# Seam between edge accumulation and the first graph layer: order and queues of the last stores and the first loads

## Chip, cores and metric

The kernel runs on one core of one Trainium2 chip. The metric is the device time of one execution in microseconds (us), as the median of several runs.

## What is computed

A graph network with four blocks, each a residual followed by a layer norm, on N = 3125 nodes with D = 96 features and E = 103125 edges (each edge in both directions, and one loop for each node), sorted by destination:

```python
edge_index = jnp.stack([src, dst])
x = _layernorm(x + _L0_gnn_ref(x, L0_gnn_weight, L0_gnn_bias, src, dst))   # one mean-like aggregation, matmul
x = _layernorm(x + _L1_gnn_ref(x, edge_index, edge_weight, W1, b1, W2, b2, W3, b3))  # three weighted GCN layers
x = _layernorm(x + _L2_gnn_ref(x, edge_index, ...))                        # two GCN layers with graph norm
x = _layernorm(x + _L3_gnn_ref(x, edge_index, edge_attr_96, ...))          # attention over the edges
```

The first block is the one next to the change:

```python
ci = jnp.clip(out_deg, 1.0, None) ** (-0.5)
cj = jnp.clip(in_deg, 1.0, None) ** (-0.5)
agg = segment_sum(feat[src] * ci[src, None], dst, N) * cj[:, None]
h = jnp.where(in_deg[:, None] > 0, agg, feat)
out = h @ weight + bias
```

## The kernel before

The work is done in four phases, one after the other, with a barrier of all engines between two of them: `examine_edges` prepares the edge lists, `add_edges` builds two dense adjacency matrices, `graph_layers` multiplies with them six times, `attention_windowed` gathers over the edges.

**`add_edges`.** The matrices are built in 25 blocks (NT = 25) of 125 destination lanes. One holds counts of edges (stored in bf16 to `c_blocks`, 800 KB a block), the other sums of edge weights (f32, to `w_blocks`, 1562.5 KB a block). Both are accumulated in one SBUF tensor, `strip`, a ring of four block slots, by one-hot matmuls on PE and additions on DVE (L786). When a block is finished (`finish`, semaphore `block_done`), SP stores its weights straight from `strip`, in rows of 500 bytes, 25 for each partition (L600, in the loop over blocks). ACT converts its counts to bf16 in five pieces (`convert`, L658, semaphore `converted`) into the tile `counts`, and SP stores that with 6400 bytes for each partition (L602). `convert` of a block first waits until the store of the block before it has landed, since there is one `counts` tile. Behind the loop SP waits for all earlier stores and then issues the two stores of the last block, weights (L609) and counts (L611), both with the semaphore `last_stored`. ACT converts the last block when all accumulation is over, in five pieces one behind the other.

**`graph_layers`.** Six passes over the 25 blocks, 150 jobs j, each 25 matmuls into one of two PSUM tiles `acc` (`main(j, t)`, t = 0 to 24): pass 0 and passes 4 and 5 with counts (L1239, tiles `c_tab`), passes 1 to 3 with weights (L1228, tiles `w_tab`). PE takes the jobs in their order, and inside job j it does the small matmuls of job j - 1: `turned(j - 1)`, a transpose of `h`, ahead of t = 9, and `product(j - 1)`, the layer's weight, ahead of t = 17. The first `product` waits for the semaphore `loaded`, that is for all 20 small loads (weights, biases, columns). Between job 0 and job 1 PE sums the counts of each node's incoming edges from the tile `crow` (L1256, 25 matmuls), inside job 2, behind t = 3, the weights of each node from the tile `wrow` (L1261, 50 matmuls in f32). DVE makes `cj` from the first sums, and `h` of every job from `cj`, so `turned(0)` stands behind `cj`. Before it makes `cj`, DVE waits for `last_stored` as well.

All transfers of this phase are issued by SP, in this order: `load(0)`, that is `c_tab[0]` (L1014), the part of `crow` that lies in the first 24 blocks (L1022), `load(1)`, 20 small loads (L1025 to L1032), then the wait for `last_stored`, the last column of `crow` (L1034), `wrow` (L1035), and `load(2)` to `load(149)`, of which each waits for the job that used its tile last. There are four `c_tab` tiles and four `w_tab` tiles. GpSimd issues no transfer here; its first work is at the end of the phase. The tiles `feat`, `g` and `wrow` lie in memory that `strip` has held.

Of the kernel before, what the change touches and what calls it, by code (L numbers as in the profile page):

```python
# [23 lines left out]
P = 128  # L24
HALF_P = P // 2
N = 3125
D = 96
# [3 lines left out]
NT = -(-N // P)  # L31
# [19 lines left out]
LANES = N // NT  # L51
SLOTS_B = 4
# [464 lines left out]
            nc.vector.tensor_copy(agg[0:D + 2, HALF:N], acc[0:D + 2, HALF:N])  # L517


def add_edges(nc, key, dst_f, ring_col, in_reach, parts, hi_f, strip, x_lanes, ident, ci, x, w_blocks, c_blocks, last_stored):  # L520

# [4 lines left out]
    with ctx:  # L526
        mem = Phase(nc, ctx, "add_edges")
        counts = mem.sb("counts", [P, NT, P], BF16)
# [42 lines left out]
        odeg_ps = mem.sem("odeg_ps")  # L571
        odeg_ready = mem.sem("odeg_ready")
        osd_ready = mem.sem("osd_ready")
        block = ctx.enter_context(nc.Block())
        LAST_ROUND = NT
        BY_ACT = G // 2
# [12 lines left out]
        def slot(q):  # L589
            return slice((q % SLOTS_B) * LANES, (q % SLOTS_B + 1) * LANES)  # L590
# [4 lines left out]
        @block.sync  # L595
        def _(sp):
            sp.dma_start(x[0:LANES], x_lanes).then_inc(x_loaded, 16)
            for b in range(NT - 1):
                sp.wait_ge(block_done, b + 1)
                sp.dma_start(w_blocks[b].rearrange("p (t c) -> p t c", c=LANES), strip[:, 1, :, slot(b)]).then_inc(weights_stored[b % SLOTS_B], 16)  # L600
                sp.wait_ge(converted, b + 1)
                sp.dma_start(c_blocks[b], counts[:].rearrange("p t c -> p (t c)")).then_inc(counts_stored, 16)  # L602
            for q in range(SLOTS_B):
                sp.wait_ge(weights_stored[q], 16 * -(-(NT - 1 - q) // SLOTS_B))
            sp.wait_ge(counts_stored, 16 * (NT - 1))
            sp.wait_ge(x_loaded, 16)
            b = NT - 1
            sp.wait_ge(block_done, b + 1)
            sp.dma_start(w_blocks[b].rearrange("p (t c) -> p t c", c=LANES), strip[:, 1, :, slot(b)]).then_inc(last_stored, 16)  # L609
            sp.wait_ge(converted, b + 1)  # L610
            sp.dma_start(c_blocks[b], counts[:].rearrange("p t c -> p (t c)")).then_inc(last_stored, 16)  # L611

        @block.gpsimd
        def _(pool):
# [22 lines left out]
        def _(act):  # L637
# [38 lines left out]
            rounds(act, body, 3)  # L676
            act.wait_ge(odeg_ready, 1)
            nc.scalar.activation(ci[:], ci[:], ACT.Sqrt).then_inc(osd_ready, 1)
            for n in range(5):
                convert(LAST_ROUND + 1, n)  # L680

        @block.tensor
# [42 lines left out]
        def _(dve):  # L725
# [132 lines left out]
            fold(LAST_ROUND + 1)  # L858
            dve.wait_ge(folded, (LAST_ROUND - 1) // SLOTS_B + 1)
            finish(LAST_ROUND + 1)  # L860
            dve.wait_ge(osd_ready, 1)
            nc.vector.reciprocal(ci[:], ci[:])


def graph_layers(nc, w_blocks, c_blocks, weights, rows, columns, kvq_w, kvq_b, kv_dram, q3_dram, ident, ci, x, eps, last_stored):

# [3 lines left out]
    PASSES = 6  # L870
# [6 lines left out]
    with ctx:  # L877
# [98 lines left out]
        mem.sems.append(last_stored)  # L976
        block = ctx.enter_context(nc.Block())
        L = LANES
        xT = w_tab[3][:].rearrange("p t c -> p (t c)")
# [25 lines left out]
        def _(sp):  # L1005
# [14 lines left out]

            load(0)
            sp.dma_start(crow[:, 0:NT - 1, :], c_rows[:, 0:NT - 1, :]).then_inc(crow_loaded, 16)  # L1022
            load(1)
            for k in range(PASSES):
                sp.dma_start(wsb[k][0:D], weights[k]).then_inc(loaded, 16)  # L1025
            sp.dma_start(wsb[0][D:D + 1], rows[0].unsqueeze(0)).then_inc(loaded, 16)
            for k in range(1, 4):
                sp.dma_start(bias_row[k][:], rows[k].partition_broadcast(P)).then_inc(loaded, 16)
            for k in range(8):
                sp.dma_start(cols[:, k:k + 1], columns[k].unsqueeze(1)).then_inc(loaded, 16)  # L1030
            sp.dma_start(wkvq[0:D, :], kvq_w).then_inc(loaded, 16)
            sp.dma_start(wkvq[D:D + 1, :], kvq_b).then_inc(loaded, 16)  # L1032
            sp.wait_ge(last_stored, 32)
            sp.dma_start(crow[:, NT - 1, :], c_rows[:, NT - 1, :]).then_inc(crow_loaded, 16)  # L1034
            sp.dma_start(wrow[:], w_blocks[:, L + 1, :].rearrange("b (t c) -> t b c", c=L)).then_inc(wrow_loaded, 16)  # L1035
            for j in range(2, JOBS):
                load(j)
# [12 lines left out]

        @block.gpsimd
        def _(pool):

            for c in range(CHUNKS):
                hi = PB * (c + 1)
                pool.wait_ge(kvq_read[0], (hi + 1) // 2)
                pool.wait_ge(kvq_read[1], hi // 2)
                whole, left = kvq(c)[:, :, 2 * D:D3], rest[0][0:L]
                if c > 0:
                    pool.wait_ge(q3_ready, c)  # L1060
                nc.gpsimd.tensor_copy(g3[0:L, chunk(c), 0:D], whole).then_inc(q_high, 1)  # L1061
# [259 lines left out]
        def _(dve):  # L1321
# [37 lines left out]
                    split_on(c - 1)  # L1359
            split_on(CHUNKS - 1)  # L1360
            dve.wait_ge(in_ps, 1)
            dve.wait_ge(last_stored, 32)
            nc.vector.tensor_scalar(pos[0:L], deg[0][0:L, 0:NT], 0.0, None, ALU.is_gt)
            nc.vector.tensor_scalar(no_in[0:L], deg[0][0:L, 0:NT], 0.0, None, ALU.is_le)
            nc.vector.memset(cj[:], 1.0)
# [1494 lines left out]
def build(nc, a):  # L2860
# [16 lines left out]
    with (  # L2877
# [20 lines left out]
                      in_reach, is_sorted, parts, hi_f, ring_col, strip, ident, eps)  # L2898
        in_order = nc.values_load(is_sorted[0:1, 0:1], min_val=0, max_val=1)
        with nc.If(in_order == 1):  # L2900
            last_stored = nc.alloc_semaphore("last_stored")
            add_edges(nc, key, dst_f, ring_col, in_reach, parts, hi_f, strip, a["x_lanes"], ident, ci, x, w_blocks, c_blocks, last_stored)
            until_added.close()
            graph_layers(nc, w_blocks, c_blocks,
                         [a[k] for k in ("L0_gnn_weight", "L1_gnn_W1", "L1_gnn_W2", "L1_gnn_W3", "L2_gnn_W1", "L2_gnn_W2")],
                         [a[k] for k in ("L0_gnn_bias", "L1_gnn_b1", "L1_gnn_b2", "L1_gnn_b3")], columns, a["kvq_w"], a["kvq_b"],
                         kv_dram, q3_dram, ident, ci, x, eps, last_stored)
# [61 lines left out]
```

## Time and profile before

| | us |
|---|---|
| median of 3 runs | 2436.9 |
| lowest and highest of the runs | 2435.78 and 2440.53 |
| time of the profiled execution | 2435.84 |
| its span, first to last instruction | 2433.9 |
| mean granted TensorE clock | 0.758 |
| PE busy | 1989.0 (82% of the span) |
| DVE busy | 1383.3 (57%) |
| ACT busy | 999.7 (41%) |
| POOL busy | 949.2 (39%) |

The profiled execution lies 1.94 us above its span and 1.06 us below the median of the runs. `add_edges` ends at about 568 us after the start of the span, pass 0 of `graph_layers` goes from there to 695 us, its passes 1 to 3 to 1115 us, the attention starts at 1388 us. All times in the text are counted from the start of the span of this execution.

### The profile page before, as it was taken

The page shows a single profiled execution, that of the slowest core. Times are in us where ns is not written, and L with a number is a line of the kernel's source. Part 1 is how long each engine was busy: PE and PEld are TensorE (multiplying, and loading weights), DVE is VectorE, ACT ScalarE, POOL GpSimd, SP SyncE. Part 2 cuts the span into 40 slices and gives each one's busy share as a digit, 9 for nine tenths or more (in the row PEclk, how much of TensorE's full clock was granted, in tenths as well). Part 3 has the DMA queues.
Part 4 walks back from the last instruction along what each step waited for, and adds up shares of the span by engine and source line. Part 5 has one row for each costly group of instructions (what it writes and reads, how often), then busy time and mean ns, then how long its engine had stood idle before and what let it go on. Part 6 is the DMA issues. An engine that isn't in the chain of part 4 may idle for free. (4 is left out here: it accounts for less than half of the span.)

```text
span 2433.9 us, 49929 instructions
## 1 busy us (share of the span) xinstructions
PE 1989.0 (82%) x14794; PEld 1725.3 (71%) x14795; DVE 1383.3 (57%) x3295; ACT 999.7 (41%) x2671; POOL 949.2 (39%) x942
## 2 busy tenths in 40 slices
PE   7888888884999999999897487777777777777775
PEld 3666666663799999998675276767676767676765
DVE  5999999995431111343223355565656565656564
ACT  4788888884210000111212243434343434343432
POOL 3123222320000000000000377777777777777775
PEclk9999999997999999999997555555555555555555
DMA  1577777888688787775652385555555555555552
GB/s 54 80 120 119 120 119 112 127 119 165 203 305 291 289 291 288 283 281 211 202 202 87 96 211 157 162 158 163 157 163 155 165 154 166 154 166 156 164 157 62
DMA packets 226472, 415.72 MB, mean 171 GB/s; under 512 B 132014, under 2 KB 151492, under 8 KB 216644
## 3 DMA queue, kind: packets, MB, share of 16 engines
q1 hardware_dynamic: 187585, 334.92, 50.9%
q0 software_dynamic: 38784, 79.48, 12.2%
q8 instruction: 59, 0.97, 0.2%
q14 instruction: 44, 0.36, 0.0%
HBM read 347.87 MB, written 66.43 MB: 170 GB/s over the span
## 5 line engine op out<-in xcount | busy, mean ns | idle before, releaser
L2321 POOL DMA_INDIRECT attention_windowed_vkv<-kv_dram,ttention_windowed_vsrc x808 | 779.0, 964 | 247.0 <-issue 228.9
L2412 PE MATMUL attention_windowed_vps_e<-attention_windowed_vwe,attention_windowed_vattr 97*128 97x96 f32 x1616 | 404.9, 432 | 100.2 <-DVE ttention_windowed_vscore L2487 72.4
L2426 PE MATMUL attention_windowed_vps_s<-attention_windowed_hot,attention_windowed_vmsg 128*104 128x32 f32 x1616 | 320.4, 362 | 180.6 <-DVE attention_windowed_vmsg L2491 156.7
L2426 PEld LDWEIGHTS attention_windowed_vps_s<-attention_windowed_hot,attention_windowed_vmsg 128*104 128x104 f32 x1616 | 296.4, 288 | 216.8 <-DVE attention_windowed_vmsg L2491 177.7
L2412 PEld LDWEIGHTS attention_windowed_vps_e<-attention_windowed_vwe,attention_windowed_vattr 97*128 97x128 f32 x1616 | 365.5, 331 | 110.2 <-issue 61.3
L1228 PE MATMUL graph_layers_acc<-graph_layers_w_tab,graph_layers_g 125*96 125x125 f32 x3750 | 417.7, 269 | 0.0
L668 ACT ACTIVATE add_edges_hot_lo<-add_edges_hot_lo,parts 128x128 bf16<-128x128 bf16 x1212 | 371.5, 387 | 88.5 <-DVE add_edges_hot_lo L750 88.5
L1228 PEld LDWEIGHTS graph_layers_acc<-graph_layers_w_tab,graph_layers_g 125*96 125x96 f32 x3750 | 406.6, 163 | 0.0
L718 PE MATMUL add_edges_ps_four<-add_edges_hot,add_edges_hot_lo 128*128 128x200 bf16 x2424 | 330.4, 257 | 0.0
L1061 POOL CAST graph_layers_g<-graph_layers_w_tab 125x480 bf16<-125x480 f32 x5 | 3.4, 672 | 807.6 <-ACT graph_layers_w_tab L1110 794.5
L2354 ACT ACTIVATE attention_windowed_vmsg<-ttention_windowed_vscore 128x32 f32<-128x32 f32 x202 | 46.3, 229 | 570.9 <-DVE ttention_windowed_vscore L2487 570.3
L1239 PE MATMUL graph_layers_acc<-graph_layers_g,graph_layers_c_tab 125*128 125x288 bf16 x1875 | 259.1, 291 | 24.3 <-DMA graph_layers_c_tab<-c_blocks 23.6
L786 DVE TENSOR_TENSOR strip<-strip,add_edges_ps_four 128x1000 f32 x202 | 245.6, 1216 | 21.2 <-PE add_edges_ps_four L718 20.4
L622 POOL MEMSET strip<- 128x500 f32 (+1 forms) x92 | 127.1, 1411 | 315.7 <-ACT add_edges_counts L658 215.5
L1239 PEld LDWEIGHTS graph_layers_acc<-graph_layers_g,graph_layers_c_tab 125*128 125x128 bf16 x1875 | 187.2, 100 | 68.9 <-issue 23.9
L2481 DVE TENSOR_TENSOR attention_windowed_vprod<-attention_windowed_vkv,attention_windowed_vps_q 128x384 f32<-128x384 f32 x202 | 111.5, 552 | 205.2 <-DMA attention_windowed_vkv<-kv_dram,ttention_windowed_vsrc 191.7
L712 PE MATMUL add_edges_ps_four<-add_edges_hot,add_edges_hot_lo 128*128 128x200 bf16 x808 | 211.1, 261 | 0.0
L1417 DVE SCALAR_TENSOR_TENSOR graph_layers_z<-graph_layers_prod,graph_layers_dis,graph_layers_b 125x96 f32<-125x96 f32 x75 | 23.9, 318 | 298.5 <-PE graph_layers_prod L1208 298.5
L718 PEld LDWEIGHTS add_edges_ps_four<-add_edges_hot,add_edges_hot_lo 128*128 128x128 bf16 x2424 | 177.4, 99 | 0.7
L706 PE MATMUL add_edges_ps_four<-add_edges_noughts,add_edges_nought 1*128 1x500 bf16 x404 | 121.0, 379 | 64.9 <-DVE strip L786 64.8
L2349 ACT ACTIVATE attention_windowed_hot_T<-attention_windowed_far,attention_windowed_one 96x512 bf16<-96x512 f32 x202 | 145.8, 722 | 18.6
L2345 ACT ACTIVATE attention_windowed_far<-attention_windowed_vdrow,minus_node 96x512 f32<-96x512 f32 x202 | 144.3, 714 | 10.2 <-DMA ttention_windowed_q_rows<-q_dram 10.2
(233 smaller groups left out, 2353.8 us busy)
## 6 DMA issues: line engine op xcount, KB each, us to landing
graph_layers_w_tab<-w_blocks SPq DMA_DIRECT2D x75, 1562.5 KB
graph_layers_c_tab<-c_blocks SPq DMA_DIRECT2D x75, 800.0 KB
w_blocks<-strip SPq DMA_DIRECT2D x25, 1562.5 KB, 14.8
attention_windowed_vattr<-in_attr_T SPq DMA_DIRECT2D x202, 192.0 KB
attention_windowed_vdrow<-dstf_dram SPq DMA_DIRECT2D x202, 192.0 KB
c_blocks<-add_edges_counts SPq DMA_DIRECT2D x25, 800.0 KB, 5.7
attention_windowed_vkv<-kv_dram,ttention_windowed_vsrc POOLq DMA_INDIRECT x808
ttention_windowed_q_rows<-q_dram SPq DMA_DIRECT2D x202, 18.0 KB
```

The lines of the kernel that those rows point to most:

```text
L622: nc.gpsimd.memset(strip[:, table, :, slot(b)][:, :, columns], 0.0).then_inc(done, 1)
L668: done = nc.scalar.activation(hot_lo[s][:, 1 + part, j, :], hot_lo[s][:, 0, j, :], ACT.Copy, scale=parts[:, part, bass.ds(g * G + j, 1)])
L712: nc.tensor.matmul(cells[:, 0], hot_lo[s][:, 0, e, :], hot[s][:, e, :], start=False, stop=m == Q4 - 1)
L718: last = nc.tensor.matmul(cells[:, 1], hot_lo[s][:, 1 + part, e, :], hot[s][:, e, :], start=False, stop=m == Q4 - 1 and part == 2)
L786: nc.vector.tensor_tensor(cells, cells, ps_four[u][:, :, 0:NT * REACH].rearrange("p c (t n) -> p c t n", n=REACH), ALU.add).then_inc(added, 1)
L1228: return nc.tensor.matmul(acc[j % 2][0:D, 0:L], g[(k - 1) % 2][0:L, t, :], w_tab[s][0:L, t, :], start=t == 0, stop=t == NT - 1)
L1239: return nc.tensor.matmul(acc[j % 2][:, 0:D3], c_tab[s][0:L, t, :], g3[0:L, t, :], start=t == 0, stop=t == NT - 1)
L2321: nc.gpsimd.indirect_dma_start(out=kv[s][:, k, :], out_offset=None, in_=kv_dram, in_offset=bass.IndirectOffsetOnAxis(ap=src4[s][:, k:k + 1 ...
L2345: nc.scalar.activation(far[s % 2][:], drow[:, s, :], ACT.Abs, bias=minus_node[0:Q_LANES, bass.ds(q, 1)]).then_inc(far_ready, 1)
L2349: nc.scalar.activation(hot_T[s][:].rearrange("p k e -> p (k e)"), far[s % 2][:], ACT.Relu, scale=-1.0, bias=one[0:Q_LANES]).then_inc(hot_T ...
L2412: nc.tensor.matmul(ps_e[s % BANKS][:, k, :], attr[:, s, k * P:(k + 1) * P], wes[:], start=True, stop=True)
L2426: last = nc.tensor.matmul(ps_s[s % 2], msg[s][:, k, :], hot[s][:, k, :], start=k == 0, stop=k == Q4 - 1)
```

## The change

In `add_edges`, the last block's counts are converted by two engines: ACT takes pieces 0, 1 and 4, DVE pieces 2 and 3 in one copy. SP no longer stores the last block's weights there; it stores the counts, with a semaphore of their own, `last_counts_stored`.

In `graph_layers`, SP issues `load(0)`, the first part of `crow`, waits for `last_counts_stored`, issues the last column of `crow`, `load(1)` and then the store of the last block's weights out of `strip`. It waits for that store (`last_stored`, now 16) before `wrow` and `load(2)`. The 20 small loads are issued by GpSimd. DVE waits for `last_stored` at the place where it did.

```diff
@@ add_edges @@
             b = NT - 1
-            sp.wait_ge(block_done, b + 1)
-            sp.dma_start(w_blocks[b].rearrange("p (t c) -> p t c", c=LANES), strip[:, 1, :, slot(b)]).then_inc(last_stored, 16)
             sp.wait_ge(converted, b + 1)
-            sp.dma_start(c_blocks[b], counts[:].rearrange("p t c -> p (t c)")).then_inc(last_stored, 16)
+            sp.wait_ge(last_converted, 1)
+            sp.dma_start(c_blocks[b], counts[:].rearrange("p t c -> p (t c)")).then_inc(last_counts_stored, 16)
...
-            for n in range(5):
+            for n in (0, 1, 4):
                 convert(LAST_ROUND + 1, n)
...
             finish(LAST_ROUND + 1)
+            dve.wait_ge(counts_stored, 16 * (NT - 1))
+            mine = slice(2 * NT // 5, 4 * NT // 5)
+            nc.vector.tensor_copy(counts[:, mine, 0:LANES], strip[:, 0, mine, slot(NT - 1)]).then_inc(last_converted, 1)
             dve.wait_ge(osd_ready, 1)
             nc.vector.reciprocal(ci[:], ci[:])
@@ graph_layers @@
             load(0)
             sp.dma_start(crow[:, 0:NT - 1, :], c_rows[:, 0:NT - 1, :]).then_inc(crow_loaded, 16)
+            sp.wait_ge(last_counts_stored, 16)
+            sp.dma_start(crow[:, NT - 1, :], c_rows[:, NT - 1, :]).then_inc(crow_loaded, 16)
             load(1)
-            for k in range(PASSES):
-                sp.dma_start(wsb[k][0:D], weights[k]).then_inc(loaded, 16)
-            ...
-            sp.dma_start(wkvq[D:D + 1, :], kvq_b).then_inc(loaded, 16)
-            sp.wait_ge(last_stored, 32)
-            sp.dma_start(crow[:, NT - 1, :], c_rows[:, NT - 1, :]).then_inc(crow_loaded, 16)
+            at = (NT - 1) % SLOTS_B * LANES
+            sp.dma_start(w_blocks[NT - 1].rearrange("p (t c) -> p t c", c=LANES), strip[:, 1, :, at:at + LANES]).then_inc(last_stored, 16)
+            sp.wait_ge(last_stored, 16)
             sp.dma_start(wrow[:], w_blocks[:, L + 1, :].rearrange("b (t c) -> t b c", c=L)).then_inc(wrow_loaded, 16)
             for j in range(2, JOBS):
                 load(j)
...
         @block.gpsimd
         def _(pool):
+            nc.gpsimd.dma_start(wsb[0][0:D], weights[0]).then_inc(loaded, 16)
+            nc.gpsimd.dma_start(wsb[0][D:D + 1], rows[0].unsqueeze(0)).then_inc(loaded, 16)
+            for k in range(1, PASSES):
+                nc.gpsimd.dma_start(wsb[k][0:D], weights[k]).then_inc(loaded, 16)
+            for k in range(1, 4):
+                nc.gpsimd.dma_start(bias_row[k][:], rows[k].partition_broadcast(P)).then_inc(loaded, 16)
+            for k in range(8):
+                nc.gpsimd.dma_start(cols[:, k:k + 1], columns[k].unsqueeze(1)).then_inc(loaded, 16)
+            nc.gpsimd.dma_start(wkvq[0:D, :], kvq_w).then_inc(loaded, 16)
+            nc.gpsimd.dma_start(wkvq[D:D + 1, :], kvq_b).then_inc(loaded, 16)
...
             dve.wait_ge(in_ps, 1)
-            dve.wait_ge(last_stored, 32)
+            dve.wait_ge(last_stored, 16)
```

## Rows read from the trace of the kernel before

**Rows 1.** The page: busy time of the engines over the span.
```profile
PE 1989.0 (82%) x14794; PEld 1725.3 (71%) x14795; DVE 1383.3 (57%) x3295; ACT 999.7 (41%) x2671; POOL 949.2 (39%) x942
```
**Rows 2.** Windows: stretch, us, busy time (instructions) by engine, clock, DMA share, GB/s.
```profile
588.00:615.00 27.00, 20.43 (x136) 16.42 (x137) 3.31 (x16) 1.28 (x5) 0.00 (x0) 0.75 0.62 186
...
900.00:1110.00 210.00, 210.00 (x1966) 210.00 (x1965) 64.57 (x258) 22.38 (x84) 0.00 (x0) 1.00 0.79 287
```
**Rows 3.** Timeline, PE, 575 to 620: start, us, what [idle before <-releaser].
```profile
588.45 4.68 PE L1239 MATMUL graph_layers_acc<-graph_layers_g,graph_layers_c_tab 125*128 125x288 bf16 x25 [23.63 <-DMA graph_layers_c_tab<-c_blocks]
598.75 2.82 PE L1256 MATMUL graph_layers_deg<-graph_layers_one_b,graph_layers_crow 25*125 25x1 bf16 x25 [5.62 <-DMA graph_layers_crow<-c_blocks]
...
604.34 0.44 PE L1190 MATMUL graph_layers_turn<-ident,graph_layers_h 125*96 125x125 f32 x1 [0.50 <-DVE graph_layers_h L1387]
...
606.02 1.64 PE L1239 MATMUL graph_layers_acc<-graph_layers_g,graph_layers_c_tab 125*128 125x288 bf16 x12
607.58 6.66 PE L1261 MATMUL graph_layers_deg<-graph_layers_one_f,graph_layers_wrow 25*125 25x1 f32 x50
```
**Rows 4.** Timeline of SP's transfers, 568 to 598: start and us of the issue.
```profile
568.89 0.52 SPq L609 DMA_DIRECT2D w_blocks<-strip  x1
571.95 2.82 SPq L611 DMA_DIRECT2D c_blocks<-add_edges_counts  x1
576.18 0.32 SPq L1014 DMA_DIRECT2D graph_layers_c_tab<-c_blocks  x1
...
577.17 10.75 SPq L1014 DMA_DIRECT2D graph_layers_c_tab<-c_blocks  x1
587.96 0.43 SPq L1025 DMA_DIRECT2D graph_layers_w<-in_L_gnn_weight  x1
...
597.00 0.26 SPq L1034 DMA_DIRECT2D graph_layers_crow<-c_blocks  x1
597.30 0.30 SPq L1035 DMA_DIRECT2D graph_layers_wrow<-w_blocks  x1
```
**Rows 5.** Timeline of ACT (first row) and DVE at the seam.
```profile
568.75 3.18 ACT L658 ACTIVATE add_edges_counts<-strip 128x625 bf16<-128x625 f32 x5 [2.17 <-DMA c_blocks<-add_edges_counts]
...
575.90 0.22 DVE L1340 MEMSET graph_layers_none<- 128x192 f32 x1 [7.89 <-PEq L84]
...
586.29 1.40 DVE L1336 TENSOR_TENSOR graph_layers_g<-graph_layers_rest,graph_layers_g 125x480 bf16<-125x480 f32 x2
601.61 0.18 DVE L1363 TENSOR_SCALAR graph_layers_pos<-graph_layers_deg 125x25 f32<-125x25 f32 x1 [13.91 <-PE graph_layers_deg L1256]
```
**Rows 6.** Issue to landing of L602, of L600, of L609, in this order.
```profile
DMA to landing us min/median/max: 5.3/5.7/8.5
...
DMA to landing us min/median/max: 14.1/14.7/15.2
...
DMA to landing us min/median/max: 15.9/15.9/15.9
```
**Rows 7.** DMA packets of 570 to 582, of 598 to 602, of 602 to 603.
```profile
DMA packets 3242, 1.77 MB, mean 147 GB/s; under 512 B 3216, under 2 KB 3216, under 8 KB 3242
...
DMA packets 702, 0.77 MB, mean 193 GB/s; under 512 B 629, under 2 KB 629, under 8 KB 702
...
DMA packets 94, 0.38 MB, mean 376 GB/s; under 512 B 39, under 2 KB 39, under 8 KB 93
```
**Rows 8.** GpSimd's transfers in the attention, the line's instructions and one in time.
```profile
L2321 POOL DMA_INDIRECT attention_windowed_vkv<-kv_dram,ttention_windowed_vsrc x808: 949/953/1380, 1389.3 to 2413.3; - x162
...
1391.97 0.95 POOL L2321 DMA_INDIRECT attention_windowed_vkv<-kv_dram,ttention_windowed_vsrc  x1 [0.30 <-issue]
```
**Rows 9.** Windows with the granted clock; the last two count L1261 alone.
```profile
598.25:598.50 0.25, 0.00 (x0) 0.00 (x0) 0.00 (x0) 0.00 (x0) 0.00 (x0) 0.57 0.21 34
...
610.00:611.00 1.00, 1.00 (x12) 1.00 (x11) 1.00 0.77 301
...
612.00:613.00 1.00, 1.00 (x6) 1.00 (x7) 0.50 0.00 0
```

More of the change, by code:

```diff
@@ L517, in _, with add_edges @@
             nc.vector.tensor_copy(agg[0:D + 2, HALF:N], acc[0:D + 2, HALF:N])
-def add_edges(nc, key, dst_f, ring_col, in_reach, parts, hi_f, strip, x_lanes, ident, ci, x, w_blocks, c_blocks, last_stored):
+def add_edges(nc, key, dst_f, ring_col, in_reach, parts, hi_f, strip, x_lanes, ident, ci, x, w_blocks, c_blocks, last_counts_stored):
     ctx = ExitStack()
@@ L573, in add_edges @@
         osd_ready = mem.sem("osd_ready")
+        last_converted = mem.sem("last_converted")
         block = ctx.enter_context(nc.Block())
@@ L860, in _, with graph_layers @@
             finish(LAST_ROUND + 1)
+            dve.wait_ge(counts_stored, 16 * (NT - 1))
+            mine = slice(2 * NT // 5, 4 * NT // 5)
+            nc.vector.tensor_copy(counts[:, mine, 0:LANES], strip[:, 0, mine, slot(NT - 1)]).then_inc(last_converted, 1)
             dve.wait_ge(osd_ready, 1)
             nc.vector.reciprocal(ci[:], ci[:])
-def graph_layers(nc, w_blocks, c_blocks, weights, rows, columns, kvq_w, kvq_b, kv_dram, q3_dram, ident, ci, x, eps, last_stored):
+def graph_layers(nc, w_blocks, c_blocks, weights, rows, columns, kvq_w, kvq_b, kv_dram, q3_dram, ident, ci, x, eps, strip, last_counts_stored, last_stored):
     PASSES = 6
@@ L975, in graph_layers @@
         tables_stored = mem.sem("tables_stored")
-        mem.sems.append(last_stored)
+        mem.sems.extend([last_counts_stored, last_stored])
         block = ctx.enter_context(nc.Block())
@@ L1022, in _ @@
             sp.dma_start(crow[:, 0:NT - 1, :], c_rows[:, 0:NT - 1, :]).then_inc(crow_loaded, 16)
+            sp.wait_ge(last_counts_stored, 16)
+            sp.dma_start(crow[:, NT - 1, :], c_rows[:, NT - 1, :]).then_inc(crow_loaded, 16)
             load(1)
-            for k in range(PASSES):
-                sp.dma_start(wsb[k][0:D], weights[k]).then_inc(loaded, 16)
[L1026 to L1031, printed above, removed]
-            sp.dma_start(wkvq[D:D + 1, :], kvq_b).then_inc(loaded, 16)
-            sp.wait_ge(last_stored, 32)
-            sp.dma_start(crow[:, NT - 1, :], c_rows[:, NT - 1, :]).then_inc(crow_loaded, 16)
+            at = (NT - 1) % SLOTS_B * LANES
+            sp.dma_start(w_blocks[NT - 1].rearrange("p (t c) -> p t c", c=LANES), strip[:, 1, :, at:at + LANES]).then_inc(last_stored, 16)
+            sp.wait_ge(last_stored, 16)
             sp.dma_start(wrow[:], w_blocks[:, L + 1, :].rearrange("b (t c) -> t b c", c=L)).then_inc(wrow_loaded, 16)
@@ L2900, in build @@
         with nc.If(in_order == 1):
+            last_counts_stored = nc.alloc_semaphore("last_counts_stored")
             last_stored = nc.alloc_semaphore("last_stored")
-            add_edges(nc, key, dst_f, ring_col, in_reach, parts, hi_f, strip, a["x_lanes"], ident, ci, x, w_blocks, c_blocks, last_stored)
+            add_edges(nc, key, dst_f, ring_col, in_reach, parts, hi_f, strip, a["x_lanes"], ident, ci, x, w_blocks, c_blocks, last_counts_stored)
             until_added.close()
@@ L2906, in build @@
                          [a[k] for k in ("L0_gnn_bias", "L1_gnn_b1", "L1_gnn_b2", "L1_gnn_b3")], columns, a["kvq_w"], a["kvq_b"],
-                         kv_dram, q3_dram, ident, ci, x, eps, last_stored)
+                         kv_dram, q3_dram, ident, ci, x, eps, strip, last_counts_stored, last_stored)
             attention_windowed(nc, a["attr_T"], a["we"], src_i, rel, minus_node, first_node, dstf_dram, kv_dram, q3_dram,
```

## The prediction

> **What bounds the kernel now.** I read the page first, then the windows, then the seam in the timeline engine by engine, and last the transfers' own views. The page shows PE as the busiest engine with 82% of the span [rows 1]. That is an average; the windows tell where it binds. From 900 to 1110 us PE is busy in all 210 us with a full clock [rows 2], so in the passes over the weights any time won before them reaches their end unchanged, and the attention starts after a barrier, so it moves with them. From 588 to 615 us PE is busy in only 20.4 of 27 us with a mean clock of 0.75 [rows 2]. The last matmul of `add_edges` starts before 565 us and PE starts again at 588.45. The seam is therefore bound by waits.
>
> The timeline of PE gives their order [rows 3]. Job 0 waits 23.63 us for `c_tab[0]`. The sums over `crow` wait a further 5.62 us for the last column of `crow`. Then `h` of job 0 lets PE transpose at 604.34, nine of the twelve matmuls at 606.02 end job 1, and job 2 starts at 606.02 + 9 x 0.13 = 607.2, with no idle time before it. I call this start the mark: from there on PE is without a gap, so what the mark wins is what the kernel wins, apart from the clock.
>
> SP's rows say why these waits end so late [rows 4]. The store of the last weights is issued at 568.89 and its 3200 rows of 500 bytes keep the transfer engines busy from 570 to 582: 3216 of 3242 packets are that small [rows 7]. It lands after 15.9 us, where the stores of the loop take 14.7 [rows 6]. The counts behind it take 2.82 us to issue and `load(1)` 10.75 us, where an issue takes 0.32 [rows 4]: SP is held up while the rows in front are worked off. Then come 20 small loads from 587.96 to 597.0, and only then the last column of `crow` and `wrow`.
>
> **The change part by part.**
>
> *Conversion.* ACT did five pieces in 3.18 us from 568.75, where the earlier counts had landed [rows 5]. Three take 3/5 of it, 1.9 us, until 570.65. DVE copies 1250 elements beside it from the same moment. The trace has no such copy; ACT's pace would make it 1.3 us, and even twice ACT's pace for one element, 2.5 us, would end at 571.3. I take 570.7 for the store of the counts, 1.2 us earlier than 571.95.
>
> *Barrier.* Without a weight store in front the issue takes 0.33 instead of 2.82 us. SP leaves at 571.0 and not at 574.8. From there to its first load it took 576.18 - 574.77 = 1.41 us, so `load(0)` goes out at 572.4, 3.8 us earlier. DVE starts 3.7 us earlier too; its chain for job 0, which ended at 587.7 [rows 5], ends at 584.0.
>
> *Job 0 and `crow`.* The counts land 5.7 us after issue [rows 6], at 576.4. `load(0)` follows them: 0.8 MB at the 0.38 MB a us of [rows 7] is 2.1 us, so it is there by 579. PE ends job 0 just behind DVE's last piece, at 585, instead of 593.1. The last column of `crow` is issued at 576.5 and not at 597.0, so the 5.62 us wait goes and the sums end by 588, not at 601.6. All this is 13 us, and none of it is the gain, because of the next two waits.
>
> *Weight store.* It is issued at 577.1, behind `crow` and `load(1)`, 8.2 us later than before, and now two things stand behind it: DVE, which makes `cj` for `h` of job 0, and SP, which has `wrow` and `load(2)` still to issue. When does it land? With nothing in front and the fastest stored row, 577.1 + 14.1 = 591.2 is the floor. `load(1)` moves its bytes from 577.6 to 579.7, while a store begins to move 1.1 us after its issue (568.89 to 570), at 578.2: 1.5 us more. The 20 small loads now run beside it. They carry 0.47 MB, 1.2 us at the rate above; if each of their 1824 rows cost what a row of the store does (3216 in 12 us), it would be 6.8 us. I take 1.2, since reads of this kind moved faster than the store's writes in every window. With a store time between 14.7 and 15.9, 15.3, it lands at 577.1 + 15.3 + 1.5 + 1.2 = 595.1; the bounds are 591.2 and 577.1 + 15.9 + 1.5 + 6.8 = 601.3.
>
> *What waits for it.* DVE began `cj` at 601.61 and PE transposed at 604.34, 2.7 us later; now that is 597.8, and job 1 ends 2.9 us later, at 600.7. PE then needs `c_tab[2]`. SP issues `wrow` first (at 595.2), and `load(2)` behind it. Before, `wrow` went out at 597.30, and its small packets fill 598 to 602 (629 packets, 0.77 MB in all, of which `wrow` is 0.3) [rows 7]. By 603 some 0.85 MB beside it have moved, just one load, and landing takes about one us more, so 6.9 us after the issue of `wrow` is the least and 607.2 - 597.3 = 9.9 the most, as PE did not wait. I take 7.7. `load(2)` was hidden before since it was issued 9.6 us ahead of its need; now it is issued 5.2 us ahead, and it becomes the last wait. The mark is 595.2 + 7.7 = 602.9, a gain of 4.3 us.
>
> *Small loads on GpSimd.* Its only transfers in the trace are indirect ones: 0.95 us each and 0.30 between them [rows 8], so 1.25 a load, 25 us for 20, from 572.3 to 597.3, and landed by 599.1 (the last column of `crow`, issued at 597.00, was there at 598.75). The first `product` comes 1.5 us behind the transpose, at 599.3: just hidden. Below, SP's own 0.45 us would end them at 581. Since PE waits for `load(2)` anyway, they may come as late as 601.5, 1.37 us each. I take no cost. The Trainium skill ("DMA: Bandwidth & Descriptors", section "Issuing engines are not separate DMA queues") says that transfers from all issuers share the same 16 engines and that a second issuer saves only issue time. By that rule the 9.0 us of SP's issues go and the 1.2 us of bytes stay, as in the sum; no row shows two issuers at once beside a store.
>
> *Clock.* After PE's idle stretch from 593.1 the granted clock falls to half, 1.2 of 2.4 GHz, at 598.4, and inside L1261, small matmuls, it falls again: 12 of these in a us at 2.4 GHz, 6 at 1.2 [rows 9]. Before, PE came to L1261 from 3 us of dense work. Now it idles from 589 to 597.8, works 3 us, and waits 2 us more. Its 50 instructions took 6.66 us [rows 3]; all fast they take 4.2, all slow 8.3. I take 7.5, a loss of 0.8. The Trainium skill ("TensorE: Matmul & The Clock Gate", Part 1) says that the slow clock is the default and activity releases it. The trace agrees; by that rule alone, all slow, the loss would be 1.7 us.
>
> **Sum.** 4.3 - 0.8 = 3.5 us. The profiled execution goes from 2435.84 to 2432.3. The median of the runs lay 1.1 above it, so I forecast 2433.4.
>
> **The rivals.**
>
> *The weight store is cheap behind the loads.* It lands near 592.5 and `load(2)` takes the least, 6.9: the mark is 599.5, the gain 7.7 - 0.8 = 6.9 us, 2430.0. For it: reads and writes partly overlap, since the transfer engines' share is far from full in many windows. Against it: L609 itself took 15.9. Chance 0.20.
>
> *The new waits eat it all.* The small loads cost the store 3 to 4 us more, it lands at 598.5, the mark is 606.3, and L1261 runs wholly at half clock: 0.9 - 1.7, no gain, 2437.5. The late store stands in front of everything now, so each us of its delay counts in full. Chance 0.17.
>
> *GpSimd's loads become the wait, and the kernel slower.* `product` stood at 605.82 before. If the 20 loads take 1.6 us each they land at 572.3 + 32 + 1.8 = 606.1, and the change gives nothing; from 1.85 us it is slower by 0.2%. At 2.2 each `product` comes at 618, 12 us late: 2449. For it: the columns and biases are made of short rows, and no direct transfer from GpSimd has been seen. Against it: 128 gathered rows take 1.25 us without exception in the median, and a direct transfer has no more rows. Chance 0.08.
>
> *The change does nothing for the mark*, as the loads were hidden: excluded, as both long waits in front of it disappear; what replaces them is priced above.
>
> **How the numbers follow.** Forecast 0.55 (gain 1 to 6.5), full gain 0.20, eaten 0.17, slower 0.08. A change of 0.2% is 4.9 us, about what a measurement of this kernel can tell from none. Faster than 2432.0 are the full gain and a fifth of the forecast: 0.31. Slower than 2441.8 is the GpSimd rival, 0.08. The rest, 0.61, is no difference. The range from 2429 to 2438.5 leaves out the slow rival and the thin end below the full gain. The likeliest case's own range is 2430.5 to 2436.
>
> **What would show it.** In the profile after: SP's first load near 572.4; PE ends job 0 at 585 and then idles before the first transpose, with DVE released by the store `w_blocks<-strip` near 595; a second idle stretch of some 2 us before the matmul of job 2, released by `c_tab`; POOL with 20 transfers of about 1.25 us from 572. The prediction fails if the store takes under 14.5 or over 20 us from its issue, if the matmul L1208 waits for GpSimd's loads, or if `load(2)` comes without a wait.

## The result and the profile after

The changed kernel takes 2430.84 us in the median of 12 runs (2429.3 to 2436.43), the kernel before beside it 2437.28 us (12 runs, 2432.69 to 2444.05). The ratio is 0.9976 with a 95% interval of [0.9965, 0.9986]: 6 us or 0.24% faster. The forecast was 2433.4 with a range from 2429 to 2438.5, and a small gain. The sign and the range held. The profile shows that most of the gain does not come from where it was forecast.

The profiled execution of the changed kernel is its slowest run, 2436.43 us, with a span of 2434.3, 0.4 us longer than the span before. So spans can't be compared directly. In both traces I measure from the last addition into `strip`, since `add_edges` itself ends at different times from run to run: the last L786 starts at 565.02 before and at 567.50 after.

Timeline of SP's transfers in the changed kernel:
```profile
574.18 0.32 SPq L611 DMA_DIRECT2D c_blocks<-add_edges_counts  x1
575.92 0.33 SPq L1017 DMA_DIRECT2D graph_layers_c_tab<-c_blocks  x1
...
578.35 1.94 SPq L1027 DMA_DIRECT2D graph_layers_crow<-c_blocks  x1
580.33 0.34 SPq L1017 DMA_DIRECT2D graph_layers_c_tab<-c_blocks  x1
580.71 0.53 SPq L1030 DMA_DIRECT2D w_blocks<-strip  x1
599.60 0.26 SPq L1032 DMA_DIRECT2D graph_layers_wrow<-w_blocks  x1
```
They answer to [rows 4]. The counts' issue no longer takes 2.82 us and `load(0)` goes out 8.4 us after the last addition, not 11.2. Then SP has nothing to issue from 581.2 to 599.6, until the weights have landed.

Timeline of PE, to set beside [rows 3]:
```profile
586.73 2.58 PE L1246 MATMUL graph_layers_acc<-graph_layers_g,graph_layers_c_tab 125*128 125x288 bf16 x10 [0.43 <-DVE graph_layers_g L1343]
589.25 2.82 PE L1263 MATMUL graph_layers_deg<-graph_layers_one_b,graph_layers_crow 25*125 25x1 bf16 x25
592.00 2.34 PE L1246 MATMUL graph_layers_acc<-graph_layers_g,graph_layers_c_tab 125*128 125x288 bf16 x9
602.42 0.44 PE L1197 MATMUL graph_layers_turn<-ident,graph_layers_h 125*96 125x125 f32 x1 [8.08 <-DVE graph_layers_h L1394]
...
608.15 1.12 PE L1246 MATMUL graph_layers_acc<-graph_layers_g,graph_layers_c_tab 125*128 125x288 bf16 x4 [1.08 <-DMA graph_layers_c_tab<-c_blocks]
609.20 10.66 PE L1268 MATMUL graph_layers_deg<-graph_layers_one_f,graph_layers_wrow 25*125 25x1 f32 x50
```
The sums over `crow` follow job 0 without the wait of 5.62 us. But PE then idles 8.08 us in front of the first transpose and 1.08 us in front of job 2. Job 2 starts 40.7 us after the last addition. Before, it was 607.0 - 565.0 = 42.0 (the prediction has 607.2; of the twelve matmuls at 606.02 eight belong to job 1, not nine, since `product` stands ahead of t = 17). And the 50 small matmuls over `wrow` take 10.66 us, not 6.66.

Who holds the transpose is seen on DVE, in the timeline and in the landing time of L1030:
```profile
572.01 0.82 DVE L863 CAST add_edges_counts<-strip 128x1250 bf16<-128x1250 f32 x1 [1.76 <-DMA c_blocks<-add_edges_counts]
...
599.68 0.18 DVE L1370 TENSOR_SCALAR graph_layers_pos<-graph_layers_deg 125x25 f32<-125x25 f32 x1 [12.26 <-DMA w_blocks<-strip]
```
```profile
DMA to landing us min/median/max: 18.9/18.9/18.9
```
Windows, with the clock behind the busy times, show that the small matmuls ran at half clock throughout. The first row lies in the wait for the store; from 624 on dense work brings the clock back:
```profile
595.00:596.00 1.00, 0.00 (x0) 0.00 (x0) 0.00 (x0) 0.00 (x0) 0.00 (x0) 0.50 1.04 122
...
614.00:616.00 2.00, 2.00 (x11) 2.00 (x11) 0.00 (x0) 0.00 (x0) 0.00 (x0) 0.50 0.00 0
...
624.00:626.00 2.00, 2.00 (x14) 1.43 (x13) 0.53 (x2) 0.00 (x0) 0.00 (x0) 0.76 0.04 8
626.00:628.00 2.00, 2.00 (x19) 1.55 (x18) 1.35 (x6) 0.56 (x2) 0.00 (x0) 1.00 0.81 240
```
GpSimd's small loads go out at a pace of 0.5 us, first and last of 20:
```profile
576.09 0.70 POOL L1050 DMA_DIRECT2D graph_layers_w<-in_L_gnn_weight  x1 [21.11 <-POOLq L84]
...
586.01 0.53 POOL L1059 DMA_DIRECT2D graph_layers_wkvq<-in_kvq_b  x1
```
Taken together the seam and pass 0 (from the last addition to the first weight matmul of pass 1) last 134.0 us, where they lasted 130.5. By this trace the changed stretch got slower. A difference that no step of the prediction looked at is in the attention, in the instructions that answer to [rows 8] (min/median/max ns, first and last start):
```profile
L2328 POOL DMA_INDIRECT attention_windowed_vkv<-kv_dram,ttention_windowed_vsrc x808: 942/946/1385, 1395.4 to 2414.2; - x162
```
Each of the 808 gathers takes 946 ns in the median and not 953. From first to last they take 1018.8 us and not 1024.0. The change doesn't touch them. The page has, for the kernel before and the changed one, their sum and mean and the idle time ahead of them:
```profile
L2321 POOL DMA_INDIRECT attention_windowed_vkv<-kv_dram,ttention_windowed_vsrc x808 | 779.0, 964 | 247.0 <-issue 228.9
```
```profile
L2328 POOL DMA_INDIRECT attention_windowed_vkv<-kv_dram,ttention_windowed_vsrc x808 | 773.9, 958 | 246.8 <-issue 225.7
```
Between two gathers lie 0.303 to 0.314 us in both traces, never more: GpSimd doesn't wait for anything there, so each ns of a gather moves the end.

### The profile page after: what moved, and what is told of

The parts are those of the page before. It is cut to its first block and busy times, and to the rows that moved or that the text cites. A ratio compares the mean times of both kernels' runs of the same rounds, so it can differ in the third digit from the quotient of the medians.

```text
span 2434.3 us, 49929 instructions
## 1 busy us (share of the span) xinstructions
PE 2000.7 (82%) x14794; PEld 1732.4 (71%) x14795; DVE 1383.1 (57%) x3296; ACT 999.5 (41%) x2669; POOL 954.6 (39%) x962
## 5 line engine op out<-in xcount | busy, mean ns | idle before, releaser
L786 DVE TENSOR_TENSOR strip<-strip,add_edges_ps_four 128x1000 f32 x202 | 240.7, 1192 | 24.2 <-PE add_edges_ps_four L718 23.4
```

The lines of the kernel that those rows point to most:

```text
L786: nc.vector.tensor_tensor(cells, cells, ps_four[u][:, :, 0:NT * REACH].rearrange("p c (t n) -> p c t n", n=REACH), ALU.add).then_inc(added, 1)
```

## The experiments

Times are medians of 5 to 13 runs, but for two single runs; ratios are to the kernel before on the same chip. The last four columns are each read from one profiled execution.

| run | us | ratio [95%] | last addition to pass 1 | sums over wrow | gather, median ns | gathers, first to last |
|---|---|---|---|---|---|---|
| before | 2437.28 | 1 | 130.5 | 6.7 | 953 | 1024.0 |
| changed | 2430.84 | 0.9976 [0.9965, 0.9986] | 134.0 | 10.7 | 946 | 1018.8 |
| e1_small_pool | 2429.15 | 0.9968 [0.9956, 0.9980] | 128.8 | 6.0 | 946 | 1018.6 |
| e2_small_sp | 2442.41 | 1.0020 [1.0006, 1.0033] | 134.0 | 9.7 | 953 | 1028.5 |
| e3_cj_free | 2429.59 | 0.9971 [0.9960, 0.9983] | 133.5 | 10.7 | 946 | 1019.1 |
| e5_late_sums | 2426.17 | 0.9955 [0.9941, 0.9968] | 125.5 | 6.2 | 946 | 1018.6 |
| f1_spare20 | 2430.93 | 0.9976 [0.9967, 0.9984] | 133.5 | 8.6 | 946 | 1017.7 |
| f2_spare1 | 2433.19 | 0.9988 [0.9978, 0.9999] | 130.9 | 6.7 | 946 | 1017.3 |
| f3_after_again | 2430.97 | 0.9975 [0.9965, 0.9985] | 133.4 | 10.7 | 946 | 1018.1 |
| f4_small_again | 2429.31 | 0.9965 [0.9952, 0.9978] | 131.3 | 8.6 | 946 | 1017.9 |
| g1_memset | one run, 2437.78 | | 132.2 | 6.3 | 957 | 1027.4 |
| g2_mid | one run, 2443.47 | | 133.9 | 8.7 | 953 | 1027.7 |
| e6_after_late_sums | 2432.00 | 0.9967 [0.9956, 0.9978] | 133.1 | 8.5 | 946 | 1016.9 |
| g3_best | 2430.68 | 0.9959 [0.9947, 0.9971] | 127.2 | 6.7 | 949 | 1020.3 |

The last four ran on a chip where the kernel before took about 4 us more, so there only the ratios compare. Where the seam's code is that of before (before, f1, f2, g1, g2) the stretch to pass 1 reads 130.5, 133.5, 130.9, 132.2 and 133.9, mean 132.2, so single traces differ by 3 us without cause in the code. The sums over `wrow` differ too, 6.7, 8.6, 6.7, 6.3 and 8.7 us, and so does the start of job 2: 42.0, 43.3, 42.3, 43.6 and 43.7 us after the last addition, mean 43.0. In the two traces of the changed kernel (changed, f3) it is 40.7 and 39.8, the sums take 10.7 both times, and the stretch lasts 133.7 us in the mean.

**The parts one by one.** e1_small_pool is the kernel before with the small loads moved alone:

```diff
             load(1)
-            for k in range(PASSES):
-                sp.dma_start(wsb[k][0:D], weights[k]).then_inc(loaded, 16)
-            ...
             sp.wait_ge(last_stored, 32)
...
         @block.gpsimd
         def _(pool):
+            nc.gpsimd.dma_start(wsb[0][0:D], weights[0]).then_inc(loaded, 16)
+            ...
```

> The kernel before with one part of the change: the 20 small loads issued by GpSimd. Everything else is as before, the weight store in front of the loads too. Theory A (the gain comes from taking 20 issues of 0.45 us out of SP's queue): the last column of crow goes out at 588 and not at 597, so PE's wait of 5.6 us behind job 0 goes, PE keeps its clock, and this part alone gives 5.6 to 7 us, all or nearly all of the 6.4 us of the whole change; the moved weight store then gives nothing. Theory B (the moved store carries the gain): this part gives clearly less than the whole change, 0 to 3 us, since the last wait simply passes to another transfer.

It is at least as fast as the whole change. Timeline of PE:
```profile
586.68 5.12 PE L1240 MATMUL graph_layers_acc<-graph_layers_g,graph_layers_c_tab 125*128 125x288 bf16 x25 [25.30 <-DMA graph_layers_c_tab<-c_blocks]
593.44 2.38 PE L1257 MATMUL graph_layers_deg<-graph_layers_one_b,graph_layers_crow 25*125 25x1 bf16 x25 [1.64 <-DMA graph_layers_crow<-c_blocks]
...
602.55 5.97 PE L1262 MATMUL graph_layers_deg<-graph_layers_one_f,graph_layers_wrow 25*125 25x1 f32 x50
```
The wait for `crow` is 1.64 us where it was 5.62, and the sums over `wrow` stand behind dense work and take 5.97 us (8.64 in f4, the same kernel, so that part of the reading is one trace's). The moved stores add nothing to this. Theory A is right on the place, but the next runs show that it explains only a small part of the 7.6 us.

e2_small_sp is the changed kernel with the small loads on SP, behind the weight store:

```diff
             sp.dma_start(w_blocks[NT - 1]..., strip[:, 1, :, at:at + LANES]).then_inc(last_stored, 16)
+            for k in range(PASSES):
+                sp.dma_start(wsb[k][0:D], weights[k]).then_inc(loaded, 16)
+            ...
             sp.wait_ge(last_stored, 16)
...
-            nc.gpsimd.dma_start(wsb[0][0:D], weights[0]).then_inc(loaded, 16)
-            ...
```

> The changed kernel, but the 20 small loads are issued by SP, directly behind the weight store and in front of the wait for it. Their 9 us of issue lie inside the 18.9 us in which the store lands. If GpSimd's queue as such is of no use once the loads stand at a better place, the time is that of the changed kernel within 1 us (6 us faster than before). If two queues are needed, because the small loads behind the store's 3200 rows on one queue come too late for the first product, PE stalls at the first product and the kernel is 2 to 6 us slower than the changed one.

Neither of the two came: it is slower than the kernel before. PE didn't stall at the first product. The timelines of SP and PE show what happened in the seam:
```profile
581.02 7.80 SPq L1032 DMA_DIRECT2D graph_layers_w<-in_L_gnn_weight  x1
...
601.37 0.28 SPq L1041 DMA_DIRECT2D graph_layers_wrow<-w_blocks  x1
```
```profile
604.18 0.44 PE L1196 MATMUL graph_layers_turn<-ident,graph_layers_h 125*96 125x125 f32 x1 [10.55 <-DVE graph_layers_h L1393]
```
The first small load is held 7.80 us behind the store's rows. The store's issue to landing is 20.9 us here, 2.0 more than in the changed kernel, and PE's wait 10.55 instead of 8.08. That is some 2 us. The kernel is 11.6 us slower than the changed one. Most of the rest is in the attention, whose gathers take 953 ns again and last 1028.5 us, 9.7 more. The median accounts for 5.7 of this; the other 4 lie in a few long gathers (55 over 965 ns where the changed kernel's trace has 47, and longer ones), and no run shows why these differ between traces.

**The last wait.** e3_cj_free takes DVE's wait for the store out of the way of `cj`:

```diff
             dve.wait_ge(in_ps, 1)
-            dve.wait_ge(last_stored, 16)
...
                 dve.wait_ge(w_deg_ps, 1)
+                dve.wait_ge(last_stored, 16)
```

> The changed kernel, but DVE waits for the weight store in front of the degrees of the weights (job 2) and no longer in front of cj. In the changed kernel PE idles 8.1 us before the first transpose and then 1.1 us before job 2, for c_tab[2]. Theory of the prediction (load(2) behind the store is the last wait): the first idle stretch goes, the second grows from 1.1 to about 9 us, and the time changes by 1 us at most. Rival (the DVE wait is what costs): the kernel gets 5 to 8 us faster than the changed one.

```profile
592.83 0.44 PE L1197 MATMUL graph_layers_turn<-ident,graph_layers_h 125*96 125x125 f32 x1 [0.50 <-DVE graph_layers_h L1393]
...
606.50 1.12 PE L1246 MATMUL graph_layers_acc<-graph_layers_g,graph_layers_c_tab 125*128 125x288 bf16 x4 [10.09 <-DMA graph_layers_c_tab<-c_blocks]
607.55 10.65 PE L1268 MATMUL graph_layers_deg<-graph_layers_one_f,graph_layers_wrow 25*125 25x1 f32 x50
```
The transpose no longer waits, job 2 waits 10.09 us in its place, and the time is that of the changed kernel (1.2 us less, with intervals that overlap). `load(2)` behind the weight store is the last wait of the changed seam, as forecast.

e5_late_sums removes that too: two loads are issued ahead of the store, one behind it, and what needs the stored weights (DVE's wait, the sums, the degrees and what is made from them) comes later.

```diff
+            load(2)
+            load(3)
             at = (NT - 1) % SLOTS_B * LANES
             sp.dma_start(w_blocks[NT - 1]..., strip[:, 1, :, at:at + LANES]).then_inc(last_stored, 16)
+            load(4)
             sp.wait_ge(last_stored, 16)
...
-                    if j == 2 and t == 3:
+                    if j == 6 and t == 3:
```

> The changed kernel with all that stood behind the weight store taken out of its way: DVE no longer waits for it in front of cj, load(2) and load(3) are issued ahead of the store and load(4) ahead of the wait for it, and the sums over wrow and the degrees made from them move from job 2 to job 6. By the prediction's account of the seam PE then goes from job 0 through job 2 with no wait over 3 us, job 2 starts near 597 in the changed kernel's trace and not at 608, and the kernel is 8 to 12 us faster than the changed one, 14 to 18 faster than before. If the loads are limited by the bytes in front of them (four loads and the store, 4.8 MB, need 20 us from 575), PE waits at job 3 or 4 instead and at most 6 us are left.

```profile
600.22 1.26 PE L1249 MATMUL graph_layers_acc<-graph_layers_g,graph_layers_c_tab 125*128 125x288 bf16 x9 [2.01 <-DMA graph_layers_c_tab<-c_blocks]
...
606.60 2.09 PE L1249 MATMUL graph_layers_acc<-graph_layers_g,graph_layers_c_tab 125*128 125x288 bf16 x9 [2.86 <-DMA graph_layers_c_tab<-c_blocks]
```
It is 4.7 us faster than the changed kernel (3.4 faster than e3, which ran on its chip), less than the 8 to 12 of the account and in line with its second sentence. PE reaches job 2 30.1 us after the last addition, as the account has it, but then meets two waits, 2.01 and 2.86 us, for `c_tab` of jobs 4 and 5: `load(4)` was held behind the store's rows, `load(5)` behind the wait for it. The seam reads 125.5 us, 5.0 less than before and 6.7 less than the mean of the five traces with the old seam. With a ratio of 0.9955 this is the fastest version that I ran.

**Where the 6 us are.** f1_spare20 is the kernel before with nothing moved. GpSimd issues copies of the 20 small loads into spare tiles in pass 1, about 735 us into the kernel:

```diff
         @block.gpsimd
         def _(pool):
+            pool.wait_ge(acc_done, 30)
+            nc.gpsimd.dma_start(spare[0][0:D], weights[0]).then_inc(spare_loaded, 16)
+            ...
+            pool.wait_ge(spare_loaded, 320)
```

> The kernel before, whole and unmoved, with 20 extra transfers: copies of the small loads into spare tiles that nothing reads, issued by GpSimd in the middle of pass 1 (behind acc_done 30), far from the seam and from the attention. In the traces so far the attention's gathers take 953 ns in the median where SP issues the small loads (before, e2) and 946 ns where GpSimd does (the changed kernel, e1, e3, e5), and 808 of them stand on the path that sets the end: 5.7 us. Theory G (GpSimd's gathers get faster once direct transfers have gone through its queue, wherever they stand): the gathers take 946 ns, the seam is as before, and the kernel is 5.7 us faster than before. Theory S (the 7 ns belong to something else in the changed kernels, or vary from run to run, and the gain is the seam's): the gathers take 953 ns and the time is that of before within 2 us.

> As f1_spare20, but with one extra transfer, a 96 x 96 weight. If any earlier direct transfer on GpSimd's queue is enough, the gathers take 946 ns and the time is 5.7 us below before. If it takes the number or the rows of all 20 (their place in the queue's memory), the gathers stay at 953 ns and so does the time.

> The changed kernel once more, beside f1 on the same chip. Both have 20 direct transfers of GpSimd; they differ in the seam alone. By theory G the changed kernel is 5.7 us plus its seam's own gain faster than before, and by its measured 6.4 us the seam's own is near 1, so it lies within 2 us of f1. By theory S it is 6 us faster than f1. The seam's own gain in the prediction was 3.5 us.

> e1_small_pool once more, beside f1 on the same chip: the small loads on GpSimd, the stores as before. Less f1 it is what the place of the small loads gives in the seam. From its trace (PE's wait behind job 0 shrank from 5.6 to 1.6 us): 2 to 5 us faster than f1, and 0 to 3 us faster than the changed kernel, which would mean that the moved store gives nothing or costs.

The four ran on one chip. f1 takes 2430.93 us and the changed kernel 2430.97. Rows of the gathers in f1 and in f2, whose only extra transfer is one 96 x 96 weight:
```profile
L2337 POOL DMA_INDIRECT attention_windowed_vkv<-kv_dram,ttention_windowed_vsrc x808: 942/946/1367, 1400.4 to 2418.1; - x162
```
```profile
L2328 POOL DMA_INDIRECT attention_windowed_vkv<-kv_dram,ttention_windowed_vsrc x808: 942/946/1389, 1386.7 to 2404.0; - x162
```
f1's seam is the old one, with PE's waits of 23.68 us for `c_tab[0]` and 4.40 us for `crow`, and still the kernel is 6.3 us faster. One transfer gives the same 946 ns and 4.1 us. So theory G's first half holds: direct transfers of GpSimd ahead of the attention go with shorter gathers, and 808 x 7 ns = 5.7 us is about all that the change gives. f3 less f1 is 0.0 us: the new seam is worth nothing that can be measured, where resampling the two sets of runs leaves 2.8 us one way and 2.0 the other. f4 is 1.6 us faster than f1, short of the 2 to 5 expected and at the edge of what these runs resolve (the ratios' intervals overlap), and as fast as the changed kernel or faster.

g1_memset puts a memset in the place of f2's transfer; g2_mid puts the transfer between the gathers:

```diff
+            pool.wait_ge(acc_done, 30)
+            nc.gpsimd.memset(spare[0][0:D], 0.0).then_inc(spare_loaded, 16)
+            pool.wait_ge(spare_loaded, 16)
```
```diff
-            with pool.Fori(1, ROUNDS) as i:
+            with pool.Fori(1, ROUNDS // 2) as i:
+                for s in range(SLOTS):
+                    gather(i, s)
+            nc.gpsimd.dma_start(spare[:], spare_from).then_inc(spare_loaded, 16)
+            with pool.Fori(ROUNDS // 2, ROUNDS) as i:
```

> As f2_spare1 (the kernel before with one extra direct transfer on GpSimd behind acc_done 30, whose gathers took 946 ns), but with a memset of the same spare tile in place of the transfer. If it is the direct transfer that makes the gathers shorter, they take 953 ns here. If any extra instruction does it (the program of GpSimd lies elsewhere in memory), they take 946 ns.

> The kernel before with one direct transfer into a spare tile in the middle of GpSimd's gathers, behind the 12th of 25 groups (8 x 4 gathers each), the loop over them split in two. If the transfer changes something that lasts, the first 384 gathers take 953 ns and the other 424 take 946 ns in one and the same trace. If the presence of the transfer in the program is what counts, all take 946 ns.

The gathers of g1, and those of g2 in two windows, ahead of the transfer (with the first six behind it) and behind it:
```profile
L2328 POOL DMA_INDIRECT attention_windowed_vkv<-kv_dram,ttention_windowed_vsrc x808: 952/957/1397, 1387.9 to 2415.3; - x162
```
```profile
L2323 POOL DMA_INDIRECT attention_windowed_vkv<-kv_dram,ttention_windowed_vsrc x390: 949/953/1393, 1393.1 to 1889.1; - x195
...
L2323 POOL DMA_INDIRECT attention_windowed_vkv<-kv_dram,ttention_windowed_vsrc x417: 949/953/1372, 1891.6 to 2420.9; - x139
```
A memset doesn't shorten them; it reads 957, 4 ns more than before. g1 has the spare tiles of f2, so they aren't what counts, and neither is the chip: e6 reads 946 on the chip of g1 and g2. A transfer amid the gathers doesn't either: 953 on both sides of it. So the second half of theory G falls: it isn't a lasting change that any direct transfer makes at the moment when it runs. It has to stand ahead of the first gather, or what counts is something else that differs between these programs, such as where GpSimd's instructions lie. The values 946, 949, 953 and 957 in different programs, each steady within its own (the median of every eighth of the gathers is the same), would fit something of that kind. No run here tells them apart.

**Clock and a last version.** e6_after_late_sums is e3 with the sums over `wrow` in job 6 and the loads in the changed kernel's order. g3_best is e5 with the weight store on ACT's queue, the loads up to `load(7)` ahead of the wait, and the sums in job 10.

```diff
+            for j in range(2, 8):
+                load(j)
-            sp.dma_start(w_blocks[NT - 1]..., strip[:, 1, :, at:at + LANES]).then_inc(last_stored, 16)
             sp.wait_ge(last_stored, 16)
...
         @block.scalar
         def _(act):
+            nc.scalar.dma_start(w_blocks[NT - 1]..., strip[:, 1, :, at:at + LANES]).then_inc(last_stored, 16)
```

> The changed kernel with DVE's wait for the weight store and the sums over wrow moved from job 2 to job 6 (loads in the changed kernel's order, so PE still waits for load(2) ahead of job 2). In both traces of the changed kernel the 50 small matmuls over wrow run wholly at half clock, in 10.7 us, where before they took 6.7 us. If that loss is what eats the won 2 us of the seam, here they stand behind dense jobs, take 5 to 7 us, and the kernel is 3 to 5 us faster than the changed one, 9 to 11 faster than before. If the clock is not what matters, it stays within 1.5 us of the changed one.

> The version that all runs so far point to: small loads on GpSimd, the counts stored first, the last weights stored from ACT's queue at the start of the phase, so that SP's loads need not queue behind its 3200 rows, SP loads up to load(7) before it waits for the store, and the sums over wrow stand in job 10. e5 (everything on SP's queue) was 4.8 us faster than the changed kernel and still had two waits for c_tab of 2.0 and 2.9 us. If the rows of two queues are worked off side by side, these waits go and it is 4 to 6 us faster than e5, 15 faster than before. If the store holds up the other queue's loads just the same, it is within 2 us of e5.

```profile
601.35 2.32 PE L1246 MATMUL graph_layers_acc<-graph_layers_g,graph_layers_c_tab 125*128 125x288 bf16 x9 [9.80 <-DMA graph_layers_c_tab<-c_blocks]
618.37 8.49 PE L1268 MATMUL graph_layers_deg<-graph_layers_one_f,graph_layers_wrow 25*125 25x1 f32 x50
```
In e6 the small matmuls take 8.49 and not 10.66 us, more than the 5 to 7 expected: the clock falls while they run (0.64 granted over them in the mean). Its ratio is 0.9967 against 0.9976, 2 us in the expected direction, but the intervals overlap and the seam reads 133.1: inconclusive on how much the clock is worth.

```profile
582.35 5.84 PE L1249 MATMUL graph_layers_acc<-graph_layers_g,graph_layers_c_tab 125*128 125x288 bf16 x25 [17.96 <-DMA graph_layers_c_tab<-c_blocks]
594.82 2.82 PE L1266 MATMUL graph_layers_deg<-graph_layers_one_b,graph_layers_crow 25*125 25x1 bf16 x25 [6.63 <-DMA graph_layers_crow<-c_blocks]
```
In g3 no job waits for its loads after these two rows, but they show the price: the store, issued by ACT 0.4 us ahead of `load(0)`, slows that transfer, which is there only 9.8 us after its issue at 572.52. The wait for `crow` is back with 6.63 us. Its ratio, 0.9959, is that of e5 within the interval.

## Why the prediction was right in range and wrong in its reason

The median lies in the range and in the likeliest case's own, 2430.5 to 2436, but 6.4 us below before, beyond the 4.9 us up to which the prediction called it no difference; it had given "faster than 2432.0" a chance of 0.31. That the number came so near is luck. The sum behind it, 3.5 us from the seam, did not come: the seam gave nothing that can be measured, and a stage that the sum left out gave the gain.

*The chain of waits: right.* None of the three signs of failure that the prediction named came. SP's first load came 2.8 us earlier (forecast 3.8), `crow` came off the path, DVE was released by the weight store, the transpose followed 2.7 us later, and `load(2)` was the last wait (e3). DVE's copy took 0.82 us, below the 1.3 to 2.5 that I gave, with no effect, as ACT's three pieces took 1.96.

*Weight store: mis-sized.* I had it land 18.0 us after its issue and it took 18.9 in the changed kernel (18.7 in its second trace). Its issue came 13.2 us after the last addition instead of 12.1, since the last column of `crow` took 1.94 us to issue. From the issue of `wrow` to job 2 it was 8.55 us, forecast 7.7. These three, 1.1, 0.9 and 0.85 us, put the mark 2.8 us later than forecast. With job 2 of before at 607.0 it won 1.3 us (2.2 in the second trace, with job 2 at 606.30) and not 4.3; against the mean of the five traces with the old seam it is 2.7.

*Clock: the term that failed.* I put a loss of 0.8 us on L1261, and 1.7 as the bound for half clock throughout. It ran at half clock throughout and took 10.66 us, a loss of 4.0. The bound was wrong since I read the pace from [rows 9], 12 matmuls in a us at full clock and 6 at half. A window counts every record that it cuts, and each of these lasts at least 242 ns in the trace, longer than the distance to the next, so a window of 1 us counts one to three too many. Longer windows, of before at full clock and of the changed kernel at half, show it:
```profile
608.00:611.00 3.00, 3.00 (x30) 3.00 (x29) 1.00 0.83 275
```
```profile
610.00:619.00 9.00, 9.00 (x44) 9.00 (x44) 0.50 0.15 60
```
From start to start it is 0.11 us at full clock and 0.21 at half, so 50 take 5.5 us or 10.5, not 4.2 or 8.3; the 6.66 us of before were 39 at full clock and the rest at half. A loss of 4.0 us is more than the mark's gain in either trace of the changed kernel, and 3.3 us against the mean of 7.4 us that L1261 takes in the five traces with the old seam is more than their 2.7. The rival "the new waits eat it all" describes the seam best, and f3 less f1 agrees in time: 0.0 us.

*Small loads on GpSimd: priced at more than twice their cost.* I took 1.25 us each from gathers; they took about 0.5, and `product` (at 604.58) didn't wait for them, so the slower rival did not come. The reading of [rows 8] was for another kind of transfer.

*What the prediction did not have.* The gain comes from the attention: gathers of 946 instead of 953 ns, 5.7 us over 808. The prediction had the attention start earlier and put a change of its length at nothing, without a reason. f1 shows that the gain appears without any edit of the seam; f2, that one transfer suffices; g1, that a memset doesn't do it; g2, that a transfer amid the gathers doesn't. The mechanism stays open.

*Not settled.* How much of e1's and f4's lead over f1 is the seam (1.6 us, unresolved), how the seam's clock falls in executions other than those traced, and what makes the gathers shorter.

## What to carry to other kernels

A transfer that other waits hang on should not be moved behind others without moving its dependants: here the sums over `crow` ended 12 us earlier and job 2 started only 1.3 us earlier, and it took moving DVE's `cj`, the next loads and the sums over the stored weights out of the store's way (e5, and g3 with the store on ACT's queue) to make the seam clearly faster. A count of instructions in a short window takes in those that it cuts; a pace is read from starts or from a long window. After a change of a few us, compare every stage of the two traces, the untouched ones too: an instruction that runs 808 times on the critical path needs only 7 ns to outweigh the edit. A kernel that has the side effect without the edit (f1) tells them apart.

## What was unexpected of the hardware

- GpSimd's gathers took 946, 949, 953 or 957 ns in the median, steady within a program and different between programs; in all nine traces with direct GpSimd transfers ahead of the attention and no transfer of ACT's it was 946.
- Direct transfers of GpSimd were issued at 0.50 to 0.56 us each, also for 128 rows; a gather of 128 rows takes 0.95 and 0.30 between two.
- Small f32 matmuls of one column took 213 ns each at half clock (10.66 us for 50) and 109 from start to start at full (the first 39 of L1261 before).
- An issue behind a store of 3200 rows was held 7.80 us in e2 and 10.75 us before; with the store on ACT's queue SP's own `load(0)` took 9.8 us to be of use.
